# Output blocks and the first key block as plain float32 products, from seven load buffers instead of five

**Trace summary.** The page is one execution under the profiler, slowest core; times in us unless marked ns, Lnnn a source line. Parts: engine busy times, 40 slices in busy tenths (PEclk is TensorE's granted clock), DMA queues, the critical chain, the costliest instruction groups (busy, mean ns, idle before and its releaser), DMA issues.

```text
span 363.1 us, 4175 instructions; the slowest of 8 cores (358.3 to 363.1 us)
## 1 busy us (share of the span) xinstructions
PE 298.0 (82%) x1400; PEld 214.9 (59%) x1400; DVE 295.0 (81%) x389; ACT 213.6 (59%) x353; POOL 13.0 (4%) x16
## 2 busy tenths in 40 slices
PE   2477788957988787798978996797979699999896
PEld 1345565635756465576556664575757568887673
DVE  2459788999999998768889999987558999999852
ACT  4367387665655663476677776663367466667512
POOL 4000100000110100000000000000000000000000
PEclk9999999999999998989999999899789989999999
DMA  8899999999566344525556665657137873660000
GB/s 181 219 255 323 314 303 329 272 336 355 211 208 205 124 160 131 225 109 197 180 202 218 227 225 205 213 206 260 74 118 250 277 283 117 233 231 0 2 0 29
DMA packets 12676, 72.68 MB, mean 200 GB/s; under 512 B 1792, under 2 KB 2688, under 8 KB 4464
## 3 DMA queue, kind: packets, MB, share of 16 engines
q1 hardware_dynamic: 12512, 72.36, 59.2%
q10 hardware_dynamic: 144, 0.07, 0.1%
HBM read 72.16 MB, written 0.26 MB: 199 GB/s over the span
## 4 chain that ended last, share of the span: by engine, by line
DVE 45%; PE 22%; issue 15%; ACT 9%; DMA 6%; SPq 2%; DVEq 0%; ACTq 0%
DVE w_lo L679 21%; DMA w_raw<-in_w 6%; PE bank L1035 5%; PE bank L1022 5%; PE bank L1028 4%; ACT w_hi L366 4%; DVE small L904 3%; DVE small L916 2%; DVE probs L922 2%; DVE s_sb L905 2%; DVE small L746 2%; DVE rope_a L732 2%; DVE s_sb L900 2%; PE bank L1157 2%; DVE oT_lo L911 2%
## 5 line engine op out<-in xcount | busy, mean ns | idle before, releaser
L679 DVE TENSOR_TENSOR w_lo<-w_raw,w_hi 128x2048 fp32r<-128x2048 f32 x65 | 149.2, 2302 | 13.3 <-ACT w_hi L366 12.5
L366 ACT ACTIVATE w_hi<-w_raw 128x1024 fp32r<-128x1024 f32 x130 | 132.2, 1053 | 14.2 <-DMA w_raw<-in_w 14.2
L1035 PE MATMUL bank<-w_hi,xT_hi 128*128 128x512 f32 x120 | 39.3, 450 | 1.7 <-ACT xT_hi L413 1.0
L469 ACT ACTIVATE s_sb<-s_sb 128x256 f32<-128x256 f32 (+1 forms) x24 | 11.7, 489 | 45.2 <-DVE s_sb L905 45.2
L1028 PE MATMUL bank<-w_hi,xT_lo 128*128 128x512 f32 x120 | 37.8, 411 | 0.0
L1022 PE MATMUL bank<-w_lo,xT_hi 128*128 128x512 f32 x120 | 34.9, 414 | 0.1
L1035 PE MATMUL bank<-w_hi,oT_hi 128*128 128x512 f32 x100 | 30.5, 426 | 4.1 <-ACT oT_hi L494 3.9
L1028 PE MATMUL bank<-w_hi,oT_lo 128*128 128x512 f32 x100 | 30.2, 425 | 2.1 <-DVE oT_lo L911 2.1
L1022 PE MATMUL bank<-w_lo,oT_hi 128*128 128x512 f32 x100 | 29.2, 409 | 2.5 <-DVE w_lo L679 2.5
L1022 PEld LDWEIGHTS bank<-w_lo,xT_hi 128*128 128x128 f32 x120 | 24.0, 202 | 6.8 <-DVE w_lo L679 1.6
L1028 PEld LDWEIGHTS bank<-w_hi,xT_lo 128*128 128x128 f32 x120 | 21.7, 189 | 9.6 <-issue 5.8
(11 more groups left out here) (132 smaller groups left out, 382.9 us busy)
## 6 DMA issues: line engine op xcount, KB each, us to landing
w_raw<-in_w SPq DMA_DIRECT2D x64, 1024.0 KB, 6.5
packed<-in_packed SPq DMA_DIRECT2D x1, 512.0 KB, 17.5
up_F<-in_upF SPq DMA_DIRECT2D x2, 256.0 KB, 9.9
gate_w<-in_gF SPq DMA_DIRECT2D x1, 504.0 KB, 17.9
up_F<-in_upF SPq DMA_DIRECT2D x1, 448.0 KB, 19.0
x<-in_x SPq DMA_DIRECT2D x1, 256.0 KB, 3.3
l_rows<-in_ctx SPq DMA_DIRECT2D x1, 256.0 KB, 3.6
fn_row<-in_fn SPq DMA_DIRECT2D x1, 256.0 KB, 11.2
```

The source lines that it names most:

```text
L366: nc.scalar.activation(split[n % SPLIT][0][:, half], raw[n % RAW][:, half], ACT.Copy).then_inc(w_hi, 1)
L469: nc.scalar.activation(sv, sv, ACT.Exp, scale=scale).then_inc(s_exp, 1)
L679: nc.vector.tensor_tensor(lo[:, :], raw[n % RAW][:, :], hi[:, :].bitcast(F32), ALU.subtract).then_inc(w_lo, 1)
L1035: nc.tensor.matmul(dst, lhs(c)[0], whi[:, c, :], start=first and c == 0, stop=False)
```

**Starting point.**

- time, median of 3 runs: 367.57 us (364.65 to 368.29)
- the profiled execution: 364.94 us, span 363.1 us on the slowest core (358.3 to 363.1)
- busy share of the span: TensorE 82%, VectorE 81%, ScalarE 59%, GpSimd 4%
- weight loads (TensorE): 59%, beside the matmuls
- granted TensorE clock, mean by core: 0.952 to 0.971
- loads: 72.16 MB from memory, 199 GB/s over the span
- chain that ended last, by engine: VectorE 45%, TensorE 22%, issue 15%, ScalarE 9%, DMA 6%
- the costliest line of that chain: line 679, VectorE's low part of a block, 21%

**Task.**

```python
x = x + _L0_xattn_ref(_layernorm(x), ctx_4096, ...)
x = x + _L0_ffn_ref(_layernorm(x), ...)
x = x + _L1_xattn_ref(_layernorm(x), ctx_4096, ctx_4096, mask_BxSxS2_ff0, ...)
x = x + _L1_ffn_ref(_layernorm(x), ...)
x = x + _L2_xattn_ref(_layernorm(x), ctx_4096, ...)
x = x + _L2_ffn_ref(_layernorm(x), ...)
x = x + _L3_xattn_ref(_layernorm(x), ctx_4096, ...)
x = x + _L3_ffn_ref(_layernorm(x), ...)

def _L1_xattn_ref(query, key, value, mask, wq, wk, wv, wo, curr_seq_pos):
    q = (query @ wq).reshape(bs, sq, HQ, DK).transpose(0, 2, 1, 3)
    k = (key @ wk).reshape(bs, sk, HKV, DK)
    v = (value @ wv).reshape(bs, sk, HKV, DV)
    ...
    q = apply_rope(q, pos)
    k = apply_rope(k, curr_seq_pos + jnp.arange(sk))
    scores = jnp.einsum('bhqd,bhkd->bhqk', q, k) / scale
    attn = jax.nn.softmax(scores + m[:, None, :, :], axis=-1)
    out = jnp.einsum('bhqk,bhkd->bhqd', attn, v)
    out = out.transpose(0, 2, 1, 3).reshape(bs, sq, HQ * DV)
    return out @ wo
```

**Modification.** The eight output blocks of L1, L2 and L3 (24 in all) and the key block of L0 are no longer split: TensorE multiplies them as plain float32, four matmuls per block, straight from the load buffer. The attention output that goes with them is one plain copy by ScalarE (for L0's key block the turned features). The load buffers become seven, the split pairs three; the buffer of an unsplit block comes free when its matmuls are done. The splits of the query blocks move to the step two ahead of their use, and those of the following stage's first blocks to steps 8 to 10. The dequantized block of F1 is put together one step earlier. GpSimd's instructions stay in the same order.

```diff
@@ -86,8 +86,19 @@
 F1_BLOCK = STREAM.index(("F1", "base"))
-RAW, SPLIT = 5, 4
-AHEAD = 3
+RAW, SPLIT = 7, 3
...
+def native(block):
...
+    return block[1] == "o" or block == ("L0", "k")
...
+SPLITTED = [b_ for b_ in STREAM if not native(b_)]
...
+SPLIT_AT = {(lay_, i_): (lay_, "q", i_ + 2) for lay_ in LAYERS for i_ in range(GROUPS - 2)}
+SPLIT_AT.update({("L1", 8): ("L2", "k", 0), ("L1", 9): ("F1", "base"), ("L1", 10): ("L2", "k", 1)})
+SPLIT_AT.update({("L2", 8): ("L3", "k", "ctx"), ("L2", 9): ("L3", "v", "ctx"), ("L2", 10): ("L3", "q", 0), ("L3", 8): ("F3", "base")})
 BLOCK = KC * D
...
@@ -156,7 +167,7 @@
         pT = [sb(f"pT{i}", 512) for i in range(2)]
-        oT = [[sb(f"oT_{p}{i}", GH * P, F32R)[:, :].rearrange("p (h r) -> p h r", h=GH) for p in ("hi", "lo")] for i in range(2)]
+        oT = [sb(f"oT{i}", GH * P)[:, :].rearrange("p (h r) -> p h r", h=GH) for i in range(2)]
         hm = sb("hm", 2 * P)
...
@@ -232,11 +243,15 @@
+        def raw_read(n):
...
+            return used(n) if native(STREAM[n]) else (w_lo, nth(SPLITTED, STREAM[n]))
...
-            return [t[:, :].rearrange("p (c n) -> p c n", c=KC) for t in split[n % SPLIT]]
+            return [t[:, :].rearrange("p (c n) -> p c n", c=KC) for t in split[SPLITTED.index(STREAM[n]) % SPLIT]]
...
@@ -252,18 +267,9 @@
-        def split_with_q(lay, i):
...
-            if lay != "L2":
-                return [at(lay, "q", i) + AHEAD] if i < GROUPS else []
-            if i == GROUPS:
-                return [at(lay, "o", i - LAG_O) + AHEAD - 1]
-            return [at(lay, "q", i) + AHEAD - 1] if 0 < i < GROUPS else []
...
-        def split_with_o(lay, i):
...
-            return [at(lay, "o", i - LAG_O) + AHEAD - (lay == "L2" and i < GROUPS)] if i >= LAG_O else []
+        def split_in(lay, i):
...
+            return [at(*SPLIT_AT[lay, i])] if (lay, i) in SPLIT_AT else []
...
@@ -317,7 +323,7 @@
                 if n >= RAW:
-                    sp.wait_ge(w_lo, n - RAW + 1)
+                    sp.wait_ge(*raw_read(n - RAW))
                 sp.dma_start(raw[n % RAW][:, :], a["w"][WEIGHTS.index(weight_of(name))]).then_inc(raw_loaded[n % RAW], 16)
...
@@ -485,13 +484,13 @@
-            def high_o(use):
+            def copy_o(use):
                 n = OUTS.index(use)
...
                     act.wait_ge(wo_done, n - 1)
-                dst = oT[n % 2][0].rearrange("p h (b r) -> p b h r", b=BPC)
-                nc.scalar.activation(dst, o_bank[n % 2][:, :].rearrange("p (b h r) -> p b h r", b=BPC, h=GH), ACT.Copy).then_inc(o_hi, 1)
+                dst = oT[n % 2].rearrange("p h (b r) -> p b h r", b=BPC)
+                nc.scalar.activation(dst, o_bank[n % 2][:, :].rearrange("p (b h r) -> p b h r", b=BPC, h=GH), ACT.Copy).then_inc(o_copied, 1)
...
@@ -506,8 +505,7 @@
             high_turned("ctx", cT[0])
-            high_turned("feat", oT[0][0])
-            high_w(at("L0", "k"))
+            high_turned("feat", oT[0])
             high_w(at("L1", "k", 0))
...
@@ -569,46 +567,39 @@
                             copy_scores_t((lay, i + 1 - LAG_S))
-                        if i == 0:
-                            high_half(at(lay, "q", 2), 1)
-                        for n in split_with_q(lay, i):
+                        for n in split_in(lay, i):
                             high_w(n)
...
                     if 0 <= i - LAG_O and i < GROUPS:
-                        high_o((lay, i - LAG_O))
+                        copy_o((lay, i - LAG_O))
                     if LAG_S <= i < GROUPS and (lay == "L1" or lay == "L2" and i > LAG_O):
...
                         copy_queries((lay, 0))
+                    if lay == "L3" and i == 0:
+                        high_w(at("L3", "q", 1))
+                        copy_queries((lay, 0))
+                        turned_keys("L3", "x")
                     if i < GROUPS:
-                        for n in split_with_q(lay, i):
+                        for n in split_in(lay, i):
                             high_w(n)
-                    if lay == "L3" and i == 0:
-                        copy_queries((lay, 0))
-                        high_w(STREAM.index(("L3", "k", "x")) + AHEAD)
-                        turned_keys("L3", "x")
-                        high_w(STREAM.index(("L3", "v", "x")) + AHEAD)
                     if 0 < i - LAG_Q < GROUPS:
...
                         copy_probs((lay, i - LAG_P), width)
-                    if i == GROUPS:
-                        for n in split_with_q(lay, i):
-                            high_w(n)
-                    for n in split_with_o(lay, i):
-                        high_half(n, 0)
                     if 0 <= i - LAG_S < GROUPS:
...
                     if GROUPS - 1 <= i < STEPS - 1:
-                        high_o((lay, i + 1 - LAG_O))
+                        copy_o((lay, i + 1 - LAG_O))
                     if GROUPS - 1 <= i < GROUPS + LAG_S - 1 and lay != "L3":
                         copy_scores_t((lay, i + 1 - LAG_S))
-                    for n in split_with_o(lay, i):
-                        high_half(n, 1)
+                    if i >= GROUPS:
+                        for n in split_in(lay, i):
+                            high_w(n)
...
@@ -620,7 +611,6 @@
             values("L2", 1)
-            high_w(at("L1", "q", 2))
             attend("L1")
...
@@ -634,7 +624,6 @@
             norm_heads(("L2", "k", 1))
-            high_half(at("L2", "q", 2), 0)
             attend("L2")
...
@@ -672,10 +661,9 @@
-                if n >= len(STREAM):
-                    return
-                dve.wait_ge(w_hi, 2 * n + 2)
-                hi, lo = split[n % SPLIT]
+                m = SPLITTED.index(STREAM[n])
+                dve.wait_ge(w_hi, 2 * m + 2)
+                hi, lo = split[m % SPLIT]
                 nc.vector.tensor_tensor(lo[:, :], raw[n % RAW][:, :], hi[:, :].bitcast(F32), ALU.subtract).then_inc(w_lo, 1)
...
@@ -836,8 +824,6 @@
             low_turned("ctx", *cT)
-            low_turned("feat", *oT[0])
-            low_w(at("L0", "k"))
...
@@ -904,13 +890,6 @@
-                def low_o(use):
-                    n = OUTS.index(use)
-                    dve.wait_ge(o_hi, n + 1)
-                    hi, lo = [o.rearrange("p h (b r) -> p b h r", b=BPC) for o in oT[n % 2]]
-                    nc.vector.tensor_tensor(lo, o_bank[n % 2][:, :].rearrange("p (b h r) -> p b h r", b=BPC, h=GH), hi.bitcast(F32),
-                                            ALU.subtract).then_inc(o_lo, 1)
...
@@ -922,46 +901,43 @@
                 for i in range(STEPS):
-                    if 0 <= i - LAG_O and i < GROUPS:
-                        low_o((lay, i - LAG_O))
                     lead = i < (LAG_O if lay == "L2" else 2)
-                    if not lead and not (lay == "L1" and i == LAG_S):
-                        for n in split_with_q(lay, i):
+                    if not lead and i < GROUPS and not (lay == "L1" and i == LAG_S):
+                        for n in split_in(lay, i):
                             low_w(n)
...
                         take_rows((lay, "q", i))
-                    if not wide and i == 0:
-                        low_w(at(lay, "q", 2))
-                    if lead and lay != "L2":
-                        for n in split_with_q(lay, i):
+                    if wide and i == 0:
+                        low_w(at("L3", "q", 1))
+                    if lead and lay == "L1" or wide and i == 1:
+                        for n in split_in(lay, i):
                             low_w(n)
...
                         take_rows(("L3", "k", "x"))
-                        low_w(STREAM.index(("L3", "k", "x")) + AHEAD)
                         n = DENSE.index(("L3", "v", "x"))
...
                         ins.then_inc(dense_free[n % 2], 1)
-                        low_w(STREAM.index(("L3", "v", "x")) + AHEAD)
+                        for n in split_in(lay, i):
+                            low_w(n)
                     if 0 <= i - LAG_S < GROUPS:
...
                     if lay == "L1" and i == LAG_S:
-                        for n in split_with_q(lay, i):
+                        for n in split_in(lay, i):
                             low_w(n)
...
                             shift_scores((lay, i + 1 - LAG_S))
-                        for n in split_with_q(lay, i):
+                        for n in split_in(lay, i):
                             low_w(n)
-                    if GROUPS - 1 <= i < STEPS - 1:
-                        low_o((lay, i + 1 - LAG_O))
-                    for n in split_with_o(lay, i):
-                        low_w(n)
-                    if lay == "L1" and i in (GROUPS, GROUPS + 1):
-                        f1_weight(i - GROUPS)
+                    if lay == "L1" and i in (GROUPS - 1, GROUPS):
+                        f1_weight(i - GROUPS + 1)
+                    if i >= GROUPS:
+                        for n in split_in(lay, i):
+                            low_w(n)
                     if lay == "L1" and i == 3:
...
```

(48 more changed lines are left out.)

**After the run.** The kernel now needs 4.5% less time.

| | before | after |
|---|---|---|
| time, median | 366.12 us (364.65 to 368.29, 4 runs) | 349.76 us (348.34 to 351.48, 4 runs) |
| ratio, with its 95% interval | | 0.9551 (0.9476 to 0.9626) |
| span of the profiled execution, slowest core | 363.1 us | 349.7 us |
| mean granted clock by core | 0.952 to 0.971 | 0.969 to 0.988 |

The change takes 16.4 us, about twice the 8.5 us that were forecast. The execution profiled after the change is the slowest of its four (351.48 us), so the two profiles lie 13.4 us apart. Some executions run longer with one die at a lower granted clock; the ratios leave those out.

What follows compares the result with a forecast made beforehand. VectorE ended last; after the change TensorE's idle time was to bound the gain. Terms: -3 (L1), -2.5 (L2), -2 (their first and last steps), +1 (L3), -2 (opening) = -8.5, from 367.57 to about 359 us, range 350 to 367.

Steps and rivals of the forecast that it cites:

- TensorE takes over as the limit: In the attention stages VectorE ends last; once the splits go, the gain is what TensorE's idle time leaves.
- 3.44 us for a plain block: On TensorE, a plain float32 block: four products of 512 columns at 0.86 us each, against 2.79 us in three products.
- 0.65 us a block, 16 us: TensorE's added time for each block multiplied as plain float32, and its sum over the 25 blocks.
- at most 5 us: In 40 us of L1, TensorE's work grows from 32.13 to about 35 us, leaving at most 5 us of gain.
- at most 4.5: In 30 us of L2, TensorE's work grows from 23.55 to about 25.5 us, leaving at most 4.5 us of gain.
- 3 and 2.5: Gains in us counted for the L1 and L2 stretches, below their bounds because latencies between the engines stay.
- 2 us more for the first and last steps of L1 and L2 together: A further gain of 2 us in the first and last steps of L1 and L2, both stages together.
- the opening: Before L1, a split of 2.30 and one of 0.68 us leave VectorE, but loads fill the time: -2 us.
- L3: In L3 TensorE has no room; the blocks' extra 0.65 us each eats what VectorE gives: +1 us.
- the loads did not hold the stages: The seven load buffers hold the loads far enough ahead; no time was counted for them.

**Why the prediction got the direction and half the size.**

**The main cause of the 16.4 us.** Before the change TensorE waited in the middle steps of L1 and L2 and, far more, in their last four steps: behind VectorE's queue, and in L2's last steps as much behind ScalarE's. The change takes 68 us out of VectorE's queue and 46 us out of ScalarE's, and TensorE runs almost without gaps. The last parts (from the fifth product with the values to the residual add) went from 29.2 to 22.9 us in L1 and from 28.5 to 23.0 in L2, the three middle steps from 27.2 to 24.5 in both.

With VectorE's removed time put back in all three stages the kernel took 380.0 and 384.6 us, and L2's middle 28.6 us. With it put back in steps 7 to 10 alone the kernel took 357.8 us: L1's last part was at 28.2 us again, L2's at 25.0. With ScalarE's removed time put back alone it took 358.05 us, with L2's last part at 25.4.

Stretches of the kernel before, on core 5: the middle of L1, its last part, F1, the last part of L2, F2.

```profile
94.11:121.33 27.22, 24.96 (x118) 17.45 (x117) 26.31 (x38) 16.68 (x27) 3.87 (x3) 1.00 0.58 193
121.33:150.95 29.62, 23.78 (x102) 17.25 (x101) 26.91 (x36) 14.47 (x23) 1.27 (x1) 0.94 0.42 144
150.95:159.16 8.21, 5.73 (x22) 4.19 (x21) 4.33 (x9) 4.16 (x9) 1.26 (x1) 0.79 0.62 251
...
220.83:249.35 28.52, 23.41 (x102) 16.94 (x101) 25.48 (x31) 17.09 (x27) 0.00 (x0) 0.94 0.65 222
249.35:262.71 13.36, 10.20 (x39) 7.60 (x38) 6.74 (x20) 4.18 (x10) 0.00 (x0) 0.74 0.41 159
```

The same stretches after the change, on core 6, without the middle:

```profile
122.62:145.54 22.92, 22.69 (x76) 11.52 (x75) 15.70 (x25) 11.06 (x18) 1.27 (x1) 1.00 0.44 151
145.54:152.56 7.02, 6.54 (x31) 4.91 (x30) 4.25 (x8) 3.23 (x9) 1.27 (x1) 1.00 1.01 309
...
213.10:236.10 23.00, 22.69 (x76) 11.52 (x75) 13.31 (x21) 11.63 (x20) 0.00 (x0) 1.00 0.49 162
236.10:247.05 10.95, 9.80 (x48) 7.15 (x47) 6.85 (x20) 4.07 (x10) 0.00 (x0) 1.00 0.98 294
```

**Right: TensorE takes over as the limit.** The forecast made TensorE the engine that ends last after the change, at 3.44 us for a plain block. After the change it is busy 24.46 of 24.46 us in L1's middle. A plain block was measured at 3.43 us; with twelve reduced products in its place the kernel took 336.2 us, 12.1 us less, so the added 0.48 us of a block is paid almost in full. The forecast had added 0.65 us a block, 16 us, a little too much: it priced the old block at 2.79 us, while one that waited for nothing took 2.89 from start to start. The Trainium skill, page FP8 and Floating Point Precision, section TensorE Precision Notes, says that true float32 takes four passes through the array. The trace agrees as far as it goes: 512 columns of the reduced type take 0.93 / 4 = 0.23 us back to back, 512 plain ones 0.86 us, 3.7 times as long.

**Wrong, and the step that failed: "at most 5 us" of gain in a stretch of L1 and "at most 4.5" in one of L2, of which 3 and 2.5 were counted.** The forecast took TensorE's busy time in these stretches (100 to 140 us and 205 to 235 us of the trace before) for its work, added 0.65 us for each plain block, and held back 2 us in each for latencies. It called them the middle, but both reach well into the last steps. The same work, from the start of the second output block to the start of the seventh in L1, and from the scores behind the third product with the values to the turning of the scores behind the sixth in L2, went from 40.6 to 33.6 us and from 30.2 to 22.9 (medians of the cores). So the two gave 7.0 and 7.3 us, more than the bounds allowed. Core 5 before, core 6 after, and core 6 with twelve reduced products in place of the plain ones:

```profile
99.60:140.18 40.58, 32.53 (x151) 22.34 (x150) 38.44 (x55) 22.29 (x38) 3.85 (x3) 1.00 0.52 176
205.11:235.45 30.34, 23.89 (x108) 16.04 (x108) 27.08 (x37) 21.98 (x39) 0.00 (x0) 0.95 0.65 235
```
```profile
103.46:137.06 33.60, 33.37 (x131) 19.06 (x129) 23.22 (x45) 12.30 (x26) 3.82 (x3) 1.00 0.45 172
199.48:222.41 22.93, 22.93 (x97) 13.48 (x96) 10.94 (x26) 10.29 (x25) 0.00 (x0) 1.00 0.62 225
```
```profile
98.97:130.34 31.37, 30.15 (x152) 22.81 (x150) 23.23 (x45) 12.15 (x26) 3.84 (x3) 1.00 0.56 209
190.74:211.87 21.13, 21.13 (x109) 15.61 (x108) 11.35 (x26) 10.61 (x27) 0.00 (x0) 1.00 0.71 248
```

In the last pair TensorE has as many and as wide matmuls as before the change, without most of the waits: busy 30.15 and 21.13 us, where before it was busy 32.53 and 23.89. So 2.4 and 2.8 us of what the forecast counted as work went away with the waits. Reckoned its way from TensorE's own work, the room is 40.6 - 30.15 - 5 x 0.65 = 7.2 us and 30.3 - 21.13 - 3 x 0.65 = 7.3 us, which is what was gained; and of the latencies 0.23 us stayed in L1 and nothing in L2. In L2 the clock is part of it: the granted clock of the stretch was 0.95 before and 1.00 after, and behind a wait of 2.39 us the scores and the four matmuls after them took 1.12 and 2.08 us, where one step earlier they took 0.65 and 1.20.

```profile
223.01 0.65 PE L1221 MATMUL bank<-qT,kT 128*64 128x256 f32 x4 [1.16 <-DVE s_sb L900]
223.60 1.20 PE L1028 MATMUL bank<-w_hi,oT_lo 128*128 128x512 f32 x4
...
232.53 1.12 PE L1221 MATMUL bank<-qT,kT 128*64 128x256 f32 x4 [2.39 <-DVE s_sb L900]
233.58 2.08 PE L1028 MATMUL bank<-w_hi,oT_lo 128*128 128x512 f32 x4
```

That VectorE's queue made these waits shows in the same two stretches: with its time put back in all three stages they took 45.8 and 28.8 us (medians), in the last steps alone 37.4 and 22.9 (so half of L1's 7.0 us sat there, and none of L2's), and with ScalarE's put back 34.7 and 24.1. In L1 the 45.8 us are more than the 40.6 before the change, so not all of them are the former waits.

**About right: 2 us more for the first and last steps of L1 and L2 together.** From the second product with the values on, what lies outside the two stretches gave 2.1 us in L1 and 1.0 in L2. L2's first part grew by 0.7 to 1.6 us on every core. L1's first part says nothing: 33.3 to 37.7 us by core after the change, but 33.3 to 33.5 on seven of eight cores when VectorE's time was put back in the last steps alone, where the code up to there is the same.

**Where the waits were: the last parts, 6.3 + 5.5 = 11.8 us.** These are TensorE's waits in L1's last steps before the change, with what ended each in brackets; all but 0.2 us of them lies in the forecast's stretch of L1.

```profile
124.46 0.65 PE L1221 MATMUL bank<-qT,kT 128*64 128x256 f32 x4 [2.11 <-DVE s_sb L900]
126.49 0.44 PE L1264 MATMUL bank<-identity,st_sb 128*128 128x128 f32 x2 [0.26 <-ACT st_sb L486]
127.89 0.66 PE L1103 MATMUL bank<-identity,rows 128*128 128x128 f32 x4 [0.97 <-POOL rows L344]
...
140.18 2.04 PE L1035 MATMUL bank<-w_hi,oT_hi 128*128 128x512 f32 x4 [2.28 <-ACT oT_hi L494]
```

These four add up to 5.6 us; after the change one wait of 0.23 us is left in that part. Only the first ended with VectorE itself; that its queue lay behind most of the time shows when it is put back. A last step has no query block, so TensorE has little work to hide a wait behind, while VectorE still had a split of 2.3 us to do in it.

Single restorations give the shares of the last parts. In L1: VectorE's time +5.3 us, ScalarE's +1.1, the following stage's splits one step later +1.1, of 6.3 gained. In L2: +2.0, +2.4 and +1.0, of 5.5. So L1's last steps were VectorE's, and in L2 ScalarE had as large a part. The restorations were made one at a time and need not add up; with five load buffers in place of seven these parts grew by 1.85 and 0.9 us too.

**Missed: the residual add and the clock behind it, 3.7 us in F1 and F2.** The forecast had no term for the splits of the following stage's first blocks, which the change moves one step ahead, and put F1 and F2 at nothing. Before the change two splits stood right ahead of L1's residual add on VectorE; after it the add came 0.34 us after the last output block. First VectorE before, then after:

```profile
146.54 4.49 DVE L679 TENSOR_TENSOR w_lo<-w_raw,w_hi 128x2048 fp32r<-128x2048 f32 x2 [0.26 <-ACT w_hi L366]
150.95 0.68 DVE L710 TENSOR_TENSOR x<-bank,x 128x512 f32<-128x512 f32 x1
```
```profile
142.91 2.29 DVE L667 TENSOR_TENSOR w_lo<-w_raw,w_hi 128x2048 fp32r<-128x2048 f32 x1 [1.69 <-ACT w_hi L365]
145.54 0.69 DVE L698 TENSOR_TENSOR x<-bank,x 128x512 f32<-128x512 f32 x1 [0.34 <-PE bank L1028]
```

Before, TensorE's last output block of L1 ended near 148.6, so the add was some 2.4 us late. TensorE then idled 2.3 us ahead of F1 and of F2, and its mean granted clock in these two was 0.79 and 0.74 on core 5, against 1.00 on all cores after the change. The Trainium skill, page TensorE: Matmul & The Clock Gate, section What's actually happening, says that the clock has two levels only, half and full. The trace agrees: F2's eight gate matmuls took 1.95 us before and 1.08 after. With the splits alone moved one step later the kernel took 353.5 us, 4.7 us more: F2 went back from 10.95 to 12.8 us, F1 to 8.5 us on half of the cores, and the two last parts grew by 1 us each. The other half took 7.0 us for F1 at a granted clock of 1.00 although TensorE idled as long before it, so what F1 itself loses is the clock's; the late add counts in the last parts. F2 took 12.2 us where its mean clock was 0.86 and 13.35 where it was 0.74, in that run as before the change. With VectorE's time alone put back F1 and F2 did not change (medians). So most of this part of the gain belongs to the place of the splits and not to VectorE's load.

**Wrong: the opening.** Forecast -2 us for a split that goes there, measured +1.9, with 41 to 47 us from core to core, and 43 to 44 us (medians) in the runs that left it as it was, against 43.6 before. The forecast itself said that loads fill the time there, and that leaves no gain to claim.

**Right in sign, small in size: L3.** Forecast +1 us, measured +2.2 (first -0.5, middle +1.1, last +1.6). TensorE was full there before, 24.68 of 24.68 us in the middle, and VectorE's time put back did not lengthen the middle (25.8 us).

**Right in the main: the loads did not hold the stages.** The forecast gave the seven buffers no term of their own. With five in place of seven, and F1's block put together a step later, the kernel took 351.7 us; by the ratios to the kernel before, the two together are worth some 3.4 us.

In sum, by the forecast's own terms: -5.5 us for the two stretches (measured -14.3), -2 for the first and last steps of L1 and L2 (measured -3.1 behind the second product with the values, and +2.6 ahead of it, of which L1's +1.4 says nothing), +1 for L3 (+2.2), -2 for the opening (+1.9, which says nothing), and nothing for F1 and F2 (-3.7). The measured terms add up to some -14 us, as medians over the cores of the two profiled executions. That the total, 349.8 us, came out only just past the forecast's 350 to 367 is in part luck: the two stretches, F1 and F2 gave 12.5 us more than forecast, and the opening, the first parts and L3 took some of that back.

**What to carry to other kernels.**

When the engine that ends last is relieved, the gain is what the next engine's own work leaves, and its busy time is not its own work: waits, and a clock that falls behind them, are partly booked as busy (here 2.4 and 2.8 us of 32.5 and 23.9). Read the waits in each part of a stage, its ramp down above all: the last steps have the least work to hide a wait behind. Look at what stands in an engine's queue right ahead of a stage's final add; work for the next stage placed there delays the whole chain, and the clock may fall in the gap. A load added to an engine can be priced by putting it back alone, stage by stage, and the same load can cost all of itself in one stage and nothing in another.

**What the runs showed of the hardware that was not expected.**

The same gap did not always lower TensorE's clock. With the splits one step later TensorE idled 1.95 us ahead of F1 on cores 0, 2 and 7 alike; the four matmuls behind it took 2.04 us on core 7 and 1.16 us on cores 0 and 2, and F1 took 8.6 us there and 7.0 us here. Why is not settled.

Work put back on an engine can cost more than the removed work did: VectorE was busy 298.0 us with its time put back and 295.0 us before the change, yet the kernel took 380.0 and 384.6 us against 364.5. TensorE's plain blocks, 12.1 us longer in all, make a part of it; the rest was not separated.
